# A graph block on one core: results, last rows and the last x after the last FFN

## The chip, the cores and the metric

One core of one Trainium2 chip runs the kernel. The metric is the device time of one execution in microseconds; the times before are the median of three runs. One further execution was profiled, and all rows below come from it.

## The reference, cut to what matters

128 x 64 nodes with 256 features each (8192 rows of x) pass two residual blocks. `adj` holds 0/1 edges of 128 graphs of 64 nodes.

```
h = relu(layernorm(x))
for l in 0..2:                       # three layers
    scores = si[:, :, None] + sj[:, None, :] + attn_b[l]   # si, sj: h @ attn_w halves
    scores = leaky(scores, 0.2); masked by adj + eye; attn = softmax(scores)
    u = layernorm(h + attn @ h) * g1 + beta1
    ff = gelu(u @ W1 + b1) @ W2 + b2
    h = layernorm(u + ff) * g2 + beta2
x = x + h
h = relu(layernorm(x))
out = x + h + h @ (weights[0] + weights[1]).T + bias[adj].sum(over neighbours)
```

The last line is what this text calls the map: relu-normed rows times a 256 x 256 matrix, plus counts of labels times the bias table, plus x.

## The kernel before, in words

The rows are cut into 16 groups of 512 (4 tiles of 128 rows, 8 graphs). A unit is one group in one layer, 48 in all; `ORDER` (L62) fixes by hand which group's unit comes when. Each unit has an index j, and the last four units, 44 to 47, are the third layer of groups 12 to 15. For each j from -3 to 50 every engine runs its own `body(j)`, most of it as eight steps c = 0 to 7, one for each chunk of the FFN's 1024 hidden features. In `body(j)` TensorE runs the FFN of unit j (`now`), while softmax and the first layernorm are made for units ahead (w = j + 1, s = j + 2, e = j + 3), and what comes behind an FFN is made for units behind: v = j - 1, a2 = j - 2, a3 = j - 3. From j = 48 on there is no `now`: the FFNs are over, and only the work behind them is left. Engines run their instructions in program order and meet at semaphores; no planner is involved.

What lies behind the last layer of a group g, by its unit's distance:

- In j = unit + 1 (v ends). SP loads x of the group again (`x_again`, L429) once x2 of the group before is whole, then the transposed adjacency (L432) once its tile is free. GpSimd adds beta2 to `x_again` (L513), makes rstd and shift of the last layernorm for a2 (L485, L487) and of y for v, and then makes x of the group, tile by tile: multiply by g2 (L549), add `x_again` (L553), into `x2[g % 2]`. Because x2 has two buffers, it first waits for both results of group g - 2 (L546). VectorE makes y (L767) and its statistics at c = 3, ScalarE norms y at c = 5 (L634).
- In j = unit + 2 (a2 ends). VectorE takes the statistics of x2 at c = 1, after a wait for all four tiles (L751). GpSimd makes rstd and shift. ScalarE makes relu-norm of four tiles (`last_n`, L650), then r_hi, its f16 copy, in one instruction (L654); at c = 2 while an FFN runs, else at c = 6. VectorE makes r_lo, the f16 rest (L799), at c = 4, else at c = 7. It casts the adjacency (L806) and makes eight one-hot tiles of labels (L810) at c = 5 and 6. SP waits for r_lo and for the maps of the group before (one `rt` tile), and issues two DMA transposes of four tiles each, r_hi and r_lo (L444, L445; recorded as L365). TensorE counts labels from the one-hots at c = 7 (L1007).
- In j = unit + 3 (a3 ends). ScalarE copies the counts (L606). TensorE makes the maps, tiles 0 and 1 at c = 4, tiles 2 and 3 at c = 5 (L992, L994), once both transposes are there (L983). VectorE makes result i at c = 6 + i (L835): map plus x2 for two tiles. At c = 7 r_lo of a2, where no FFN runs, stands ahead of result 1. SP stores each result (L450).

At j = 48 these three are groups 15, 14 and 13; at j = 49 they are none, 15 and 14; at j = 50 only 15 is left.

Of the kernel before, what the change touches and what calls it, by code (L numbers as in the profile page):

```python
# [32 lines left out]
ALU = mybir.AluOpType  # L33
ACT = mybir.ActivationFunctionType
# [8 lines left out]
L = 3  # L43
LABELS = 16
LO = 32
R = 4
# [70 lines left out]
def gnn_block(nc, x, adj, adjt_g, attn_w, attn_b, w1, b1, w2, b2, g1, g1_row, beta1, beta1_row, g2, beta2, wl, lab, out):  # L117
# [7 lines left out]
    with ctx:  # L125
# [183 lines left out]
        x_again_ready = sem("x_again_ready")  # L309
        last_stats = sem("last_stats")  # L310
# [6 lines left out]
        rt_in = sem("rt_in")  # L317
# [27 lines left out]

        def part(k):

            return slice(k * (C // K), (k + 1) * (C // K))
# [6 lines left out]

        def wait(eng, semaphore, value):

            if not isinstance(value, int) or value > 0:
                eng.wait_ge(semaphore, value)

        @block.sync
        def _(sp):
            def turn(to, of, done):

                sp.dma_start_transpose(to.rearrange("p r k i -> p (r k) i"), of[:, :, :].rearrange("p r d -> p (r d)")).then_inc(done, 16)  # L365
# [31 lines left out]
            def body(j):  # L397
                e, w, v, a2, a3 = (Unit(j + i) for i in (3, 1, -1, -2, -3))
# [34 lines left out]
                if w.there():  # L433

                    sp.wait_ge(h_hi_ready, w.done(1, 1))
                    wait(sp, hidden, upto(v, C))
                    turn(ht[w.j % 2][:, 0, :, :, :], h_hi, ht_in)
                    sp.wait_ge(h_lo_ready, w.done(1, 1))
                    turn(ht[w.j % 2][:, 1, :, :, :], h_lo, ht_in)
                if a2.ends():  # L440
                    g = a2.group()
                    sp.wait_ge(r_lo_ready, g + 1)
                    wait(sp, mapped, g * 2)
                    turn(rt[:, 0, :, :, :], r_hi, rt_in)  # L444
                    turn(rt[:, 1, :, :, :], r_lo, rt_in)  # L445
# [11 lines left out]
        def _(pool):  # L457
# [31 lines left out]
            def body(j):  # L489
# [47 lines left out]
                if v.there():  # L537
# [9 lines left out]
                    for r in range(R):  # L547
                        pool.wait_ge(xn_ready, v.done(R, r + 1))
# [9 lines left out]
        def _(act):  # L558
# [21 lines left out]
            def body(j):  # L580
                a3, a2, v, now, w, s, e = (Unit(j + i) for i in (-3, -2, -1, 0, 1, 2, 3))
                for c in range(C):
# [61 lines left out]
                    if c == (2 if now.there() else 6) and a2.ends():  # L644

                        g = a2.group()
                        act.wait_ge(last_rstd, g * 2 + 2)
                        wait(act, r_lo_ready, g)
                        for r in range(R):
                            nc.scalar.activation(last_n[:, r, :], x2[a2.group() % 2][:, r, :], ACT.Relu, bias=shift[:, LN_LAST, r:r + 1],  # L650
                                                 scale=rstd[:, LN_LAST, r:r + 1]).then_inc(last_norm, 1)
                        act.wait_ge(last_norm, g * R + R)
                        wait(act, rt_in, g * 32)
                        nc.scalar.activation(r_hi[:, :, :], last_n, ACT.Copy).then_inc(r_hi_ready, 1)  # L654
# [15 lines left out]
        def _(dve):  # L670
# [59 lines left out]
            def body(j):  # L730
                a3, a2, v, now, w, s, e = (Unit(j + i) for i in (-3, -2, -1, 0, 1, 2, 3))
                for c in range(C):
# [16 lines left out]
                    if last_step:  # L749

                        dve.wait_ge(x_ready, a2.done(R, R))  # L751
                        statistics(LN_LAST, x2[a2.group() % 2], last_stats)
# [42 lines left out]
                    if c == (4 if now.there() else 7) and a2.ends():  # L795
                        g = a2.group()
                        wait(dve, rt_in, g * 32)
                        dve.wait_ge(r_hi_ready, g + 1)
                        nc.vector.tensor_tensor(r_lo[:, :, :], last_n, r_hi[:, :, :], ALU.subtract).then_inc(r_lo_ready, 1)  # L799
# [29 lines left out]
                    if c in (6, 7) and a3.ends():  # L829

                        g = a3.group()
                        i = c - 6
# [4 lines left out]
                                                       op0=ALU.mult, op1=ALU.add).then_inc(result_ready, 1)  # L837
                    coming = Unit(MEASURED_IN.get(j, -1)) if c == 7 else e
# [60 lines left out]
        def _(pe):  # L899
# [36 lines left out]
            def body(j):  # L936
                a3, a2, v, now, w, s, e = (Unit(j + i) for i in (-3, -2, -1, 0, 1, 2, 3))
                for c in range(C):
# [41 lines left out]
                    if c in (4, 5) and a3.ends():  # L980
                        g = a3.group()

                        pe.wait_ge(rt_in, g * 32 + 32)  # L983
# [79 lines left out]
```

## Time and profile before

| | us |
|---|---|
| median of 3 runs (lowest, highest) | 1408.85 (1407.24, 1411.49) |
| the profiled execution | 1411.37 |
| its span, first to last instruction | 1409.6 |
| TensorE matmuls busy | 1299.6 |
| VectorE busy | 1172.4 |
| ScalarE busy | 990.1 |
| GpSimd busy | 883.2 |
| mean granted TensorE clock | 0.991 |

The span is the time between the first and the last instruction of the profiled execution. An engine's busy time is the sum of the spans of its compute instructions; waiting, semaphores and DMA issues do not count. TensorE's matmuls overlap each other, so its busy share is not its share of peak. The granted clock is a share of full speed.

### The profile page before, as it was taken

What the parts mean: (1) busy time and instruction counts of PE and PEld (TensorE: products, weight loads), DVE (VectorE), ACT (ScalarE), POOL (GpSimd) and SP (SyncE); (2) the same over time, 40 slices, a digit from 0 to 9 for tenths busy, and PEclk for the clock granted to TensorE, in tenths of its full rate; (3) what the DMA queues carried; (4) which work ended last, traced back from release to release, by engine and by line L of the source; (5) the groups of instructions that cost most, each with busy time, mean ns of one, the idle gap of its engine ahead of it and who ended that gap; (6) DMA issues with size and microseconds to landing.
All of it is one profiled execution on the core that took longest, in us unless ns stands there. A gap on an engine that the chain in (4) does not pass through costs nothing.

```text
span 1409.6 us, 25037 instructions
## 1 busy us (share of the span) xinstructions
PE 1299.6 (92%) x8496; PEld 888.1 (63%) x8496; DVE 1172.4 (83%) x3352; ACT 990.1 (70%) x1613; POOL 883.2 (63%) x1157
## 2 busy tenths in 40 slices
PE   5899999998989999899998989999898999999894
PEld 4566666665656766576675657667565666776562
DVE  5788988889888988888979888898989879788563
ACT  3576877866777677768776776777678677767642
POOL 2455775766576657765775776577567666657742
PEclk9999999999999999999999999999999999999997
DMA  8121211212132223220312222022222112202223
GB/s 269 20 60 31 35 46 30 50 39 68 35 68 65 53 46 71 47 57 16 70 48 46 64 54 57 17 61 75 45 57 45 43 27 38 38 16 53 53 70 80
DMA packets 177487, 76.25 MB, mean 54 GB/s; under 512 B 145968, under 2 KB 173648, under 8 KB 177360
## 3 DMA queue, kind: packets, MB, share of 16 engines
q1 hardware_dynamic: 177360, 74.66, 23.2%
q8 instruction: 67, 1.10, 0.3%
q14 instruction: 60, 0.49, 0.1%
HBM read 32.69 MB, written 8.39 MB: 29 GB/s over the span
## 4 chain that ended last, share of the span: by engine, by line
PE 46%; DVE 22%; ACT 14%; issue 7%; POOL 7%; DMA 2%; SPq 0%; ACTq 0%; DVEq 0%; POOLq 0%
PE ps_f L927 17%; PE ps_h L914 17%; DVE dots_junk L745 4%; DVE act_lo L861 4%; PE ps_a L970 3%; PE ps_a L992 3%; DVE stage L810 3%; ACT ps_h L597 3%; ACT y L634 2%; DVE stats L718 2%; PE ps_a L1007 2%; PE ps_t L953 2%; POOL rstd L485 2%; DVE stats L759 2%; ACT h_hi L621 1%
## 5 line engine op out<-in xcount | busy, mean ns | idle before, releaser
L914 PE MATMUL ps_h<-ht,w_hi 128*128 128x512 f16 x1536 | 459.2, 381 | 40.1 <-DVE act_lo L861 34.9
L597 ACT ACTIVATE ps_h<-ps_h,b_f 128x512 f32<-128x512 f32 x384 | 253.1, 659 | 286.7 <-PE ps_h L914 286.0
L927 PE MATMUL ps_f<-w_hi,act_hi 128*128 128x256 f16 x1536 | 419.5, 273 | 10.4 <-DVE y L767 10.4
L927 PE MATMUL ps_f<-w_hi,act_lo 128*128 128x256 f16 x1536 | 419.1, 273 | 0.0
L927 PE MATMUL ps_f<-w_lo,act_hi 128*128 128x256 f16 x1536 | 419.1, 273 | 0.0
L861 DVE SCALAR_TENSOR_TENSOR act_lo<-ps_h,act_hi 128x512 f16<-128x512 f32 x384 | 262.2, 685 | 88.6 <-ACT act_hi L601 84.7
L914 PE MATMUL ps_h<-ht,w_lo 128*128 128x512 f16 x768 | 292.1, 380 | 0.0
L526 POOL TENSOR_TENSOR hb<-h,g_r 128x256 f32<-128x256 f32 x192 | 156.0, 844 | 196.4 <-ACT h L615 196.4
L485 POOL TENSOR_TENSOR rstd<-var,half 128x4 f32<-128x4 f32 x128 | 172.1, 1344 | 135.4 <-DVE neg_mean L728 135.4
L914 PEld LDWEIGHTS ps_h<-ht,w_hi 128*128 128x128 f16 x1536 | 146.1, 98 | 152.4 <-DVE act_lo L861 46.8
L601 ACT ACTIVATE act_hi<-ps_h 128x512 f16<-128x512 f32 x384 | 229.3, 597 | 12.2
L927 PEld LDWEIGHTS ps_f<-w_hi,act_hi 128*128 128x128 f16 x1536 | 150.4, 98 | 65.0 <-issue 24.2
L927 PEld LDWEIGHTS ps_f<-w_lo,act_hi 128*128 128x128 f16 x1536 | 150.5, 98 | 46.7 <-issue 0.3
L927 PEld LDWEIGHTS ps_f<-w_hi,act_lo 128*128 128x128 f16 x1536 | 150.4, 98 | 17.6
L533 POOL TENSOR_TENSOR hb<-hb,c_r 128x256 f32<-128x256 f32 x192 | 152.9, 826 | 0.2
L914 PEld LDWEIGHTS ps_h<-ht,w_lo 128*128 128x128 f16 x768 | 75.4, 98 | 91.3 <-issue 1.3
L745 DVE CUSTOM_DVE_ANT_0 dots_junk<-xs,attn_r,attn_b_r 128x256 f32<-128x256 f32 x192 | 127.9, 666 | 2.5 <-POOL xs L553 2.3
L745 DVE CUSTOM_DVE_ANT_0 dots_junk<-xs,attn_r 128x256 f32<-128x256 f32 x192 | 118.8, 619 | 0.0
L549 POOL TENSOR_TENSOR xs<-y,g_r 128x256 f32<-128x256 f32 x128 | 109.2, 853 | 0.0
L634 ACT ACTIVATE y<-y,shift,rstd 128x256 f32<-128x256 f32 x192 | 99.1, 590 | 11.2 <-POOL shift L487 11.2
L553 POOL TENSOR_TENSOR xs<-xs,beta_r 128x256 f32<-128x256 f32 x128 | 99.4, 777 | 10.0
L767 DVE SCALAR_TENSOR_TENSOR y<-ps_f,hb 128x512 f32<-128x512 f32 x96 | 61.7, 684 | 46.0 <-PE ps_f L927 46.0
(99 smaller groups left out, 1950.1 us busy)
## 6 DMA issues: line engine op xcount, KB each, us to landing
x_in<-in_x SPq DMA_DIRECT2D x16, 512.0 KB, 4.2
stage<-in_x SPq DMA_DIRECT2D x16, 512.0 KB, 4.5
out<-stage SPq DMA_DIRECT2D x32, 256.0 KB, 2.2
stage<-in_w SPq DMA_DIRECT2D x6, 1024.0 KB, 9.1
adjt_in<-in_adj_t SPq DMA_DIRECT2D x32, 128.0 KB, 4.2
adj_in<-in_adj SPq DMA_DIRECT2D x16, 128.0 KB, 2.7
attn_r<-in_attn_w SPq DMA_DIRECT2D x1, 768.0 KB, 5.1
ht<-h_hi SPq DMA_TRANSPOSE x48, 3.2
```

The source lines that it names most:

```text
L485: nc.gpsimd.tensor_tensor(rstd[:, ln, :], var[:, ln, :], half[:, :], ALU.pow).then_inc(done, 1)
L526: nc.gpsimd.tensor_tensor(hb[w.j % 2][:, r, :], h[:, r, :], g1_r[:, w.p, :], ALU.mult).then_inc(hg_ready, 1)
L533: nc.gpsimd.tensor_tensor(hb[w.j % 2][:, r, :], hb[w.j % 2][:, r, :], c1_r[:, w.p, :], ALU.add).then_inc(hb_ready, 1)
L549: nc.gpsimd.tensor_tensor(to[:, r, :], xn[:, r, :], g2_r[:, v.p, :], ALU.mult).then_inc(xg_ready, 1)
L553: nc.gpsimd.tensor_tensor(to[:, r, :], to[:, r, :], rest(r), ALU.add).then_inc(x_ready, 1)
L597: nc.scalar.activation(held[:, :], held[:, :], ACT.Gelu, bias=b1_f[:, now.p, c:c + 1], scale=1.0 / (SA * SW)).then_inc(act_ready, 1)
L601: nc.scalar.activation(act_hi[:, c % RING, :], held[:, :], ACT.Copy, scale=SA).then_inc(act_hi_ready, 1)
L634: nc.scalar.activation(xn[:, r, :], y[:, r, :], ACT.Identity, bias=shift[:, LN_Y, r:r + 1], scale=rstd[:, LN_Y, r:r + 1]).then_inc(xn_read ...
L745: nc.vector.tensor_tensor_reduce(dots_junk[:, i, :], xs[X_OF[s.j]][:, r, :], attn_r[:, s.p, i, :], 1.0 / SA, attn_b_r[:, s.p:s.p + 1] if i ...
L861: nc.vector.scalar_tensor_tensor(out=act_lo[:, chunk % RING, :], in0=ps_h[(of.j * C + chunk) % HELD][:, :], scalar=SA, in1=act_hi[:, chunk ...
L914: mm = nc.tensor.matmul(ps_h[(v.j * C + c) % HELD][:, :], a[:, v.p, k, c * P:(c + 1) * P], ht[v.j % 2][:, b, :, k, :], start=(k == 0 and n ...
L927: mm = nc.tensor.matmul(ps_f[r // 2][:, r % 2, :], a[:, c % RING, r * P:(r + 1) * P], b[:, v.p, c, :], start=(c == 0 and r % 2 == 0 and n ...
```

## The change

While no FFN runs (j = 48 to 50): both results of a3 are made at c = 6, ahead of r_lo of a2; the relu-norm, r_hi, r_lo and the transposes go by halves of two tiles, so that four transposes are issued where two were, each after a wait for its own half; the maps of tiles 0 and 1 wait for the first half's transposes only (a second semaphore, `rt_in[0]`). For the last group (unit 47) tiles 2 and 3 of x are made by VectorE at c = 6 of j = 48, tiles 0 and 1 by GpSimd as before. In every group the statistics of x2 wait per tile, SP waits for r_hi alone ahead of the first transpose, and ScalarE waits for the old transposes ahead of the relu-norm instead of ahead of r_hi.

```diff
@@ -307,6 +307,8 @@
         x_ready = sem("x_ready")
 
         x_again_ready = sem("x_again_ready")
+        xg_last = sem("xg_last")
+        x_last = sem("x_last")
         last_stats = sem("last_stats")
         last_mv = sem("last_mv")
         last_var = sem("last_var")
@@ -314,7 +316,7 @@
         last_norm = sem("last_norm")
         r_hi_ready = sem("r_hi_ready")
         r_lo_ready = sem("r_lo_ready")
-        rt_in = sem("rt_in")
+        rt_in = [sem(f"rt_in{i}") for i in range(2)]
         adjt_h_ready = sem("adjt_h_ready")
         onehot_ready = sem("onehot_ready")
         counted = sem("counted")
@@ -343,6 +345,14 @@
             for j in range(-BEFORE, U + AFTER):
                 body(j)
 
+        def shared(unit):
+
+            return HALVES[1] if unit.j == U - 1 else ()
+
+        def row_parts(running):
+
+            return ((range(R), 2),) if running else ((HALVES[0], 1), (HALVES[1], 1))
+
         def part(k):
 
             return slice(k * (C // K), (k + 1) * (C // K))
@@ -352,6 +362,15 @@
             return v.done(each, each)
 
         block = ctx.enter_context(nc.Block())
+
+        def in_halves(g):
+
+            return sum(not Unit(SLOT_OF[n, L - 1] + 2).there() for n in range(g))
+
+        def turned_before(eng, g):
+
+            wait(eng, rt_in[0], in_halves(g) * 32)
+            wait(eng, rt_in[1], g * 32)
 
         def wait(eng, semaphore, value):
 
@@ -360,9 +379,9 @@
 
         @block.sync
         def _(sp):
-            def turn(to, of, done):
-
-                sp.dma_start_transpose(to.rearrange("p r k i -> p (r k) i"), of[:, :, :].rearrange("p r d -> p (r d)")).then_inc(done, 16)
+            def turn(to, of, done, inc=16):
+
+                sp.dma_start_transpose(to.rearrange("p r k i -> p (r k) i"), of.rearrange("p r d -> p (r d)")).then_inc(done, inc)
 
             def load_columns():
                 for tile, row in ((g1_c, g1), (beta1_c, beta1), (b1_c, b1)):
@@ -395,7 +414,7 @@
                     sp.dma_start(lab_f[first:first + LABELS, :], lab).then_inc(lab_in, 16)
 
             def body(j):
-                e, w, v, a2, a3 = (Unit(j + i) for i in (3, 1, -1, -2, -3))
+                e, w, now, v, a2, a3 = (Unit(j + i) for i in (3, 1, 0, -1, -2, -3))
                 coming = Unit(MEASURED_IN.get(j, -1))
                 if j == -BEFORE:
                     sp.dma_start(x_in[e.group() % 2][:, :, :], x_g[0]).then_inc(x_loaded[e.group() % 2], 16)
@@ -434,15 +453,20 @@
 
                     sp.wait_ge(h_hi_ready, w.done(1, 1))
                     wait(sp, hidden, upto(v, C))
-                    turn(ht[w.j % 2][:, 0, :, :, :], h_hi, ht_in)
+                    turn(ht[w.j % 2][:, 0, :, :, :], h_hi[:, :, :], ht_in)
                     sp.wait_ge(h_lo_ready, w.done(1, 1))
-                    turn(ht[w.j % 2][:, 1, :, :, :], h_lo, ht_in)
+                    turn(ht[w.j % 2][:, 1, :, :, :], h_lo[:, :, :], ht_in)
                 if a2.ends():
                     g = a2.group()
-                    sp.wait_ge(r_lo_ready, g + 1)
                     wait(sp, mapped, g * 2)
-                    turn(rt[:, 0, :, :, :], r_hi, rt_in)
-                    turn(rt[:, 1, :, :, :], r_lo, rt_in)
+                    done = 0
+                    for rows, n in row_parts(now.there()):
+                        tiles = slice(rows[0], rows[-1] + 1)
+                        done += n
+                        sp.wait_ge(r_hi_ready, g * 2 + done)
+                        turn(rt[:, 0, tiles, :, :], r_hi[:, tiles, :], rt_in[done - 1])
+                        sp.wait_ge(r_lo_ready, g * 2 + done)
+                        turn(rt[:, 1, tiles, :, :], r_lo[:, tiles, :], rt_in[done - 1])
                 if a3.ends():
                     g = a3.group()
                     for i in range(2):
@@ -545,6 +569,8 @@
                         to, rest = x2[v.group() % 2], lambda r: x_again[:, r, :]
                         wait(pool, result_ready, (v.group() - 1) * 2)
                     for r in range(R):
+                        if r in shared(v):
+                            continue
                         pool.wait_ge(xn_ready, v.done(R, r + 1))
                         nc.gpsimd.tensor_tensor(to[:, r, :], xn[:, r, :], g2_r[:, v.p, :], ALU.mult).then_inc(xg_ready, 1)
                         pool.wait_ge(xg_ready, v.done(R, r + 1))
@@ -645,13 +671,15 @@
 
                         g = a2.group()
                         act.wait_ge(last_rstd, g * 2 + 2)
-                        wait(act, r_lo_ready, g)
-                        for r in range(R):
-                            nc.scalar.activation(last_n[:, r, :], x2[a2.group() % 2][:, r, :], ACT.Relu, bias=shift[:, LN_LAST, r:r + 1],
-                                                 scale=rstd[:, LN_LAST, r:r + 1]).then_inc(last_norm, 1)
-                        act.wait_ge(last_norm, g * R + R)
-                        wait(act, rt_in, g * 32)
-                        nc.scalar.activation(r_hi[:, :, :], last_n, ACT.Copy).then_inc(r_hi_ready, 1)
+                        wait(act, r_lo_ready, g * 2)
+                        turned_before(act, g)
+                        for rows, n in row_parts(now.there()):
+                            for r in rows:
+                                nc.scalar.activation(last_n[:, r, :], x2[a2.group() % 2][:, r, :], ACT.Relu, bias=shift[:, LN_LAST, r:r + 1],
+                                                     scale=rstd[:, LN_LAST, r:r + 1]).then_inc(last_norm, 1)
+                            tiles = slice(rows[0], rows[-1] + 1)
+                            act.wait_ge(last_norm, g * R + rows[-1] + 1)
+                            nc.scalar.activation(r_hi[:, tiles, :], last_n[:, tiles, :], ACT.Copy).then_inc(r_hi_ready, n)
                     if c == 3 and j == -BEFORE:
                         prepare_w1(0, range(K))
                         prepare_w2(0, range(K))
@@ -748,8 +776,12 @@
                     last_step = c == 1 and a2.ends()
                     if last_step:
 
-                        dve.wait_ge(x_ready, a2.done(R, R))
-                        statistics(LN_LAST, x2[a2.group() % 2], last_stats)
+                        for r in range(R):
+                            if r in shared(a2):
+                                dve.wait_ge(x_last, r - R // 2 + 1)
+                            else:
+                                dve.wait_ge(x_ready, a2.done(R, r + 1))
+                            nc.vector.bn_stats(stats[:, LN_LAST, r, :], x2[a2.group() % 2][:, r, :]).then_inc(last_stats, 1)
                     mix_step = c == 2 and w.there()
                     if mix_step:
 
@@ -794,9 +826,13 @@
                                                        op0=ALU.mult, op1=ALU.subtract).then_inc(h_lo_ready, 1)
                     if c == (4 if now.there() else 7) and a2.ends():
                         g = a2.group()
-                        wait(dve, rt_in, g * 32)
-                        dve.wait_ge(r_hi_ready, g + 1)
-                        nc.vector.tensor_tensor(r_lo[:, :, :], last_n, r_hi[:, :, :], ALU.subtract).then_inc(r_lo_ready, 1)
+                        turned_before(dve, g)
+                        done = 0
+                        for rows, n in row_parts(now.there()):
+                            tiles = slice(rows[0], rows[-1] + 1)
+                            done += n
+                            dve.wait_ge(r_hi_ready, g * 2 + done)
+                            nc.vector.tensor_tensor(r_lo[:, tiles, :], last_n[:, tiles, :], r_hi[:, tiles, :], ALU.subtract).then_inc(r_lo_ready, n)
                     if c in (5, 6) and a2.ends():
 
                         g = a2.group()
@@ -826,15 +862,23 @@
                                                 ALU.add).then_inc(adj_f_ready, 1)
                         dve.wait_ge(adj_f_ready, n + 1)
                         nc.vector.tensor_scalar(off[e.group() % OFFS][:, :, :], adj_f[:, :, :], 0.0, MASKED, ALU.is_le, ALU.mult).then_inc(off_ready, 1)
-                    if c in (6, 7) and a3.ends():
-
+                    for i in ((c - 6,) if now.there() and c >= 6 else range(2) if not now.there() and c == 6 else ()):
+                        if not a3.ends():
+                            continue
                         g = a3.group()
-                        i = c - 6
                         wait(dve, stored[i], g * 16)
                         dve.wait_ge(mapped, g * 2 + i + 1)
                         nc.vector.scalar_tensor_tensor(out=result[:, 2 * i:2 * i + 2, :], in0=ps_a[i][:, :, :],
                                                        scalar=1.0 / (SL * SL), in1=x2[a3.group() % 2][:, 2 * i:2 * i + 2, :],
                                                        op0=ALU.mult, op1=ALU.add).then_inc(result_ready, 1)
+                    if c == 6 and v.there() and shared(v):
+                        dve.wait_ge(x_again_ready, (v.group() + 1) * R)
+                        dve.wait_ge(result_ready, (v.group() - 1) * 2)
+                        for r in shared(v):
+                            dve.wait_ge(xn_ready, v.done(R, r + 1))
+                            nc.vector.tensor_tensor(x2[v.group() % 2][:, r, :], xn[:, r, :], g2_r[:, v.p, :], ALU.mult).then_inc(xg_last, 1)
+                            dve.wait_ge(xg_last, r - R // 2 + 1)
+                            nc.vector.tensor_tensor(x2[v.group() % 2][:, r, :], x2[v.group() % 2][:, r, :], x_again[:, r, :], ALU.add).then_inc(x_last, 1)
                     coming = Unit(MEASURED_IN.get(j, -1)) if c == 7 else e
                     entry_step = c == 7 and j in MEASURED_IN and coming.there() or j == -BEFORE and c == 0
                     if entry_step:
@@ -980,7 +1024,10 @@
                     if c in (4, 5) and a3.ends():
                         g = a3.group()
 
-                        pe.wait_ge(rt_in, g * 32 + 32)
+                        if c == 4 and in_halves(g + 1) > in_halves(g):
+                            pe.wait_ge(rt_in[0], in_halves(g + 1) * 32)
+                        else:
+                            pe.wait_ge(rt_in[1], g * 32 + 32)
                         pe.wait_ge(counts_ready, g + 1)
                         wait(pe, result_ready, g * 2)
                         pe.wait_ge(wl_ready, 2)
```

## Rows read from the trace of the kernel before

**Rows 1.** The page: busy time, share of the span, instructions.
```profile
PE 1299.6 (92%) x8496; PEld 888.1 (63%) x8496; DVE 1172.4 (83%) x3352; ACT 990.1 (70%) x1613; POOL 883.2 (63%) x1157
```

**Rows 2.** Windows by stage: start:end, length, busy by engine, PEclk, DMA share, GB/s.
```profile
1340.00:1368.70 28.70, 28.70 (x207) 19.52 (x205) 16.86 (x51) 16.02 (x27) 12.16 (x18) 1.00 0.30 83
1368.70:1409.60 40.90, 20.15 (x107) 10.44 (x104) 16.61 (x48) 9.19 (x16) 11.53 (x17) 0.82 0.27 71
```

**Rows 3.** Chain of waits that ended last: start, us, what.
```profile
1374.52 6.45 issue
...
1381.01 0.73 POOL x L549
...
1387.02 1.42 DVE stats L718 x4
...
1390.71 0.03 ACT stage L650
...
1399.71 1.46 PE ps_a L992 x6
...
1405.92 0.23 PE ps_a L994
```

**Rows 4.** Timeline of VectorE: start, us, engine, line, operation, count, idle before.
```profile
1368.86 1.29 DVE L767 SCALAR_TENSOR_TENSOR y<-ps_f,hb 128x512 f32<-128x512 f32 x2 [2.61 <-PE ps_f L927]
...
1374.75 0.68 DVE L835 SCALAR_TENSOR_TENSOR stage<-ps_a,x 128x512 f32<-128x512 f32 x1
1379.10 1.23 DVE L799 TENSOR_TENSOR r_lo<-stage,r_hi 128x1024 f16<-128x1024 f32 x1 [3.68 <-ACT r_hi L654]
1380.25 0.68 DVE L835 SCALAR_TENSOR_TENSOR stage<-ps_a,x 128x512 f32<-128x512 f32 x1
```

**Rows 5.** Timelines of SP's queue and of VectorE, group 13.
```profile
1356.95 1.24 SPq L365 DMA_TRANSPOSE rt<-r_hi  x1
...
1350.58 1.23 DVE L799 TENSOR_TENSOR r_lo<-stage,r_hi 128x1024 f16<-128x1024 f32 x1 [0.50 <-ACT r_hi L654]
```

**Rows 6.** Waits over the whole span: us in sum, times, longest.
```profile
DVE stats L718 <- POOL x L553: 11.7, 3, 6.1
```

**Rows 7.** Timeline of ScalarE, groups 15 and 14.
```profile
1362.92 0.60 ACT L601 ACTIVATE act_hi<-ps_h 128x512 f16<-128x512 f32 x1
...
1373.87 2.08 ACT L634 ACTIVATE y<-y,shift,rstd 128x256 f32<-128x256 f32 x4 [9.21 <-POOL shift L487]
1375.85 2.06 ACT L650 ACTIVATE stage<-x,shift,rstd 128x256 f32<-128x256 f32 x4
```

**Rows 8.** Two-input instructions beside GpSimd and alone: timelines, and one line's durations in ns.
```profile
1281.54 0.93 DVE L745 CUSTOM_DVE_ANT_0 dots_junk<-xs,attn_r,attn_b_r 128x256 f32<-128x256 f32 x1 [0.34 <-POOL xs L553]
...
1285.60 0.47 DVE L745 CUSTOM_DVE_ANT_0 dots_junk<-xs,attn_r,attn_b_r 128x256 f32<-128x256 f32 x1
...
1283.01 0.91 POOL L549 TENSOR_TENSOR xs<-y,g_r 128x256 f32<-128x256 f32 x1
...
L793 DVE SCALAR_TENSOR_TENSOR h_lo<-h,h_hi x48: 1206/1210/1812, 47.6 to 1327.3; 128x1024 f16<-128x1024 f32 x48
```

**Rows 9.** SP's queue and data: issue of the last r_lo, and a window under it.
```profile
1396.51 1.33 SPq L365 DMA_TRANSPOSE rt<-r_lo  x1
...
1396.50:1397.00 0.50, 0.00 (x0) 0.00 (x0) 0.00 (x0) 0.00 (x0) 0.00 (x0) 1.00 1.10 215
```

**Rows 10.** TensorE's clock and last maps: windows, then its timeline.
```profile
1381.00:1381.50 0.50, 0.00 (x0) 0.00 (x0) 0.00 (x0) 0.00 (x0) 0.49 (x1) 0.96 0.00 0
...
1384.87:1388.31 3.44, 3.44 (x15) 1.69 (x15) 1.29 (x4) 0.00 (x0) 2.04 (x3) 0.50 0.24 82
...
1393.63:1398.50 4.87, 0.00 (x0) 0.00 (x0) 1.82 (x2) 0.72 (x2) 0.00 (x0) 1.00 0.44 83
...
1374.88 1.91 PE L1007 MATMUL ps_h<-stage,pick 128*48 128x512 f16 x8 [1.72 <-DVE stage L810]
...
1390.04 0.28 PE L994 MATMUL ps_a<-lab_halves,counts 48*128 48x256 f16 x1
```

## The prediction

> **What bounds the kernel now.** I read the page first, then the busy time by stretches, the chain that ended last, and the timelines of each engine over the last 40 us. The page has TensorE busy for 92% of the span [rows 1]. The stretches show where it is not: from 1340 to 1368.7 us TensorE is busy for all 28.70 us; from 1368.7 us on, after the last FFN, it is busy for 20.15 of 40.90 us, at a mean granted clock of 0.82 [rows 2]. So the body is bound by matmuls and only the tail is open. An edit in the body has to shorten a TensorE stretch to count; an edit in the tail counts when it shortens the chain.
>
> The chain of the tail [rows 3] runs: after y of group 15 is normed by ScalarE 6.45 us of nothing; GpSimd makes x tile by tile from 1381.01; VectorE's statistics start at 1387.02; GpSimd makes rstd; ScalarE starts relu-norm (L650) at 1390.71; r_hi, r_lo, two transposes; the maps of four tiles from 1399.71 to 1406.15; the last result; end 1409.6. What is empty before 1381.01? GpSimd waits until both results of group 13 are out, since x of group 15 overwrites their buffer. VectorE does the first of them at 1374.75, but the second stands behind r_lo of group 14, which waits for ScalarE's r_hi until 1379.10; it starts at 1380.25 [rows 4]. The maps of group 13 were over by then: TensorE makes the counts of group 14 after them, and those start at 1374.88 [rows 10]. So the second result waited for nothing but its place in VectorE's order.
>
> **The body: edits costed at nothing.** While an FFN runs, the results keep their places and r_hi/r_lo stay whole. SP may now issue the r_hi transpose before r_lo is there; but SP comes to it after the h transposes or the maps of the group before, e.g. at 1356.95, when r_lo (1350.58, 1.23 us) had long been ready [rows 5]: no price. ScalarE's wait for old transposes moves ahead of L650; those landed some 10 us or more earlier. VectorE's statistics wait per tile instead of for all four, worth up to three tiles (1.05 us) each time VectorE really waits. It does so three times in the run, 11.7 us in sum, of which 6.1 is the tail's [rows 6]. Of the other two, the one at 1310.7 is followed by a ScalarE chain that hangs on GpSimd and the x load, and the one at 1339.5 lies under the solid TensorE stretch. I take 0, range 0 to 1.
>
> **Step 1, x of group 15.** Both results of group 13 now follow the onehots: they start at 1374.75; two such instructions took 1.29 (the y pair of rows 4), so the buffer is free at 1376.04 and GpSimd can start at 1376.1 instead of 1381.01 (group 15's first two y tiles are there by then; four take 2.08 from 1373.87 [rows 7]). GpSimd alone needs 5.98 for four tiles (1381.01 to just before 1387.02). Now it makes two (4 instructions, 2.98) and VectorE the other two (4 instructions). Nothing in the trace is a VectorE multiply of this form, so bounds: alone, a 128x256 instruction steps about 0.4 (a custom one with two SBUF inputs: 0.47 and 0.41 when GpSimd is idle), 1.7 in sum. Beside GpSimd the same custom instruction took 0.93 and stepped 0.86, and GpSimd's took up to 0.91 instead of 0.72; a 128x1024 one of L793 takes 1.21 at best and up to 1.81 [rows 8]. I take 0.86 a step, the row with both engines on two-input work: 4 x 0.86 = 3.44, both done at 1379.5. The other end is 1377.8 for VectorE and 1379.1 for GpSimd.
>
> The Trainium skill, page "SBUF — State Buffer", section "Who interferes with whom", has a rule for this: a VectorE instruction with two SBUF inputs and a GpSimd instruction that reads SBUF exclude one another, and the later one waits for the whole of the earlier. The trace agrees that they slow each other. Taken at its word, each pair would cost 0.69 + 0.38 = 1.07, both would be done at 1380.4 and the end would be 0.8 later. It speaks against the sharing.
>
> Is the sharing worth anything, then? Without it GpSimd would end at 1382.1 and the last tile's statistic at 1382.45; with it they end at 1382.3 (below). By the slow price the sharing buys next to nothing here, and it delays r_lo of group 14, which now stands behind it. The gain is the earlier start.
>
> **Step 2, r_lo of group 14 in VectorE's way.** ScalarE, which starts L650 of group 14 at 1375.85 as before, now does two tiles (1.08), half of r_hi (0.60 by a 128x512 copy), two tiles, the other half: ready at 1377.55 and 1379.15 [rows 7]. VectorE comes at 1379.5; a half of r_lo is half of 1.23 plus its wait, 0.65: 1380.2 and 1380.85. Statistics of group 15 then start at 1380.85, against 1387.02: **6.2 us** earlier. From there to ScalarE's L650 the same instructions take the same 3.69 (1387.02 to 1390.71): 1384.54.
>
> **Step 3, transposes and maps of group 14.** A transpose of four tiles held SP 1.24 to 1.33 and landed 3.2 after its issue [rows 5, 9]; data of about 210 GB/s flow from when the issue ends, which for 128x1024 f16 is 1.25, and 0.62 is left for completion. Halving: data 0.63, completion 0.62; the issue lies between half (0.62) and whole (1.28), no row decides, I take the middle, 0.95, so 2.2 to land. Two transposes become four. r_lo's first half goes at 1380.2, then 1381.15 and 1382.1: halves landed at 1382.4 and 1384.3. ScalarE's new wait, all of group 14 landed before L650 of group 15, passes at 1384.3, just ahead of 1384.54: no cost at this price, 1.5 us if half a transpose costs as much as a whole. TensorE can start the maps of group 14 at 1382.4, 2.5 earlier than 1384.87. The clock is at its lower level then (it fell near 1381.5, 4.7 us after the last matmul): the first two tiles took 3.44 (1384.87 to 1388.31), the next two 1.96 at the upper level [rows 10]. So: 1385.85 and 1387.8.
>
> **Step 4, the new order binds once.** VectorE must now take both results of group 14 before r_lo of group 15. The second is there at 1387.8, so result to 1388.55, r_lo's first half at 1389.2, although ScalarE had r_hi's first half at 1386.2. SP could not use it before 1387.8 anyway (it waits for the maps, since there is one rt), and its r_hi issue lasts to 1388.8: price 0.4. Queued behind that result are r_lo and both transposes of it; TensorE's counts of group 15 (1.9 us) run meanwhile. Transposes: r_lo first half 1389.25, then 1390.2 and 1391.15; landed at 1391.45 and 1393.35. From L650 to the start of the maps that is 6.9, against 9.0 before (1390.71 to 1399.71): **2.1 us**.
>
> **Step 5, the last maps.** Before, four tiles took 6.44 (1399.71 to 1406.15), nearly all at the lower level: TensorE was idle from 1393.63, and the clock, still whole over the 4.87 us to 1398.5, fell there [rows 10]. Now TensorE is idle only from about 1389.8 to 1391.45, less than either of the two idle stretches after which it fell. At the upper level two tiles take 1.96: 1391.45 to 1393.4, and to 1395.35. That is 3.9, **2.5 us** less. From the last map to the end stays 3.45 (1406.15 to 1409.6): end at 1398.8.
>
> **Sum.** 6.2 + 2.1 + 2.5 = 10.8 us. The profiled run was 1411.37 us, of which the span 1409.6; it lay 2.5 above the median of the runs shown, 1408.85. 1411.37 - 10.8 = 1400.6; against the median 1408.85 - 10.8 = 1398.05, which I forecast.
>
> **Rivals.**
> *The clock stays low.* TensorE's work in the tail is sparse; the last maps may still run at the lower level. Then 6.44 from 1391.45: 1397.9, end 1401.3, gain 8.3, 1400.55. For it: the clock fell after both idle stretches. Against: it held through the 1.72 us of idle ahead of the counts at 1374.88.
> *Half a transpose costs a whole one* (1.28 issue, 3.2 to land): group 14 landed at 1386.0 delays L650 of 15; maps of 14 end 1388.8; r_lo's first half goes at 1390.25, the last lands at 1396.05, end 1401.5, gain 8.1, 1400.75.
> *Light case:* VectorE and GpSimd don't disturb each other and issues halve (0.64). r_lo's first half is ready at 1378.45 and lands at 1380.4, ahead of the clock's fall; maps of 14 end at 1384.3, r_lo of 15 goes at 1386.6, last landing 1389.8, end 1395.9: gain 13.7, 1395.15.
> *The other side, slower:* slices of a tile make the transpose's issue dear. Per half issue I above 1.5 the chain is: group 14 landed 1381.45 + 3I, maps 1.96, four issues 4I + 1.25, maps 1.96, 3.45, i.e. end at 1390.1 + 7I. It equals 1409.6 at I = 2.8, over twice the whole transpose's row; at 3.5 it ends at 1414.6, 5.0 slower, 1413.85. Nothing in the trace shows such a price, but none shows a half either.
> *No effect to be seen:* I between 2.2 and 3.4 would hide it; or the new waits cost as much elsewhere.
>
> **How the numbers follow.** Forecast 0.50; clock 0.18; whole price 0.12; light 0.11; no effect 0.05; slower 0.04. From the light case to the heavy ones with a microsecond for the median of a few runs: 1394.8 to 1402.2. 0.3% is 4.2 us, about what a measurement of this kernel can tell from no change; all four faster cases exceed it: 0.91 faster, 0.05 same, 0.04 slower.
>
> **What would show it.** Right: both results of group 13 back to back at about 1374.8; GpSimd's x at 1376.1, two tiles; statistics of group 15 near 1380.9; two-input instructions at 0.8 to 0.9 on VectorE beside GpSimd; SP's half issues; clock 1.00 in the last maps. Wrong: statistics still waiting for GpSimd past 1382; L650 waiting for a transpose; r_lo of 15 released by ScalarE rather than by the result ahead of it; last maps at 1.72 a tile; or TensorE idle appearing before 1368 us.

## The result, and the profile after

The changed kernel took 1402.65 us in the median of six runs (1399.52 to 1403.36) against 1409.9 (1407.04 to 1411.71) of the kernel before: a ratio of 0.9946, 95% interval 0.9934 to 0.9957, or 7.6 us less (6.1 to 9.3). A second comparison gave 0.995 (0.9935 to 0.9965). I had forecast 1398.05 and at most 1402.2: the direction was right, the gain of 10.8 too large, and the time lies outside the range, above it. Of the 4.6 us between forecast and median 1.05 is the base: the kernel before stood at 1408.85 in three runs and at 1409.9 in six. About half of it, 2.3, is in the sum, and the profile shows where; the rest is told at the end. The profiled execution took 1403.36 (span 1401.3) against 1411.37 (span 1409.6), 8.0 less.

Busy time of the changed kernel by stretches (start:end, length, busy by engine, PEclk, DMA share, GB/s), to be laid beside [rows 2]; the third row is the stretch of the first three tiles of group 14's maps, the fourth that of the second half of the last maps:
```profile
1340.00:1369.00 29.00, 29.00 (x208) 19.71 (x207) 16.21 (x49) 16.01 (x27) 12.33 (x18) 1.00 0.30 83
1369.00:1401.30 32.30, 18.48 (x106) 9.83 (x104) 20.17 (x54) 9.71 (x18) 8.96 (x13) 0.89 0.34 90
...
1383.02:1388.18 5.16, 5.16 (x21) 2.53 (x22) 3.34 (x12) 2.44 (x5) 1.41 (x2) 0.50 0.56 152
...
1395.00:1397.80 2.80, 2.21 (x16) 1.24 (x15) 0.69 (x1) 0.00 (x0) 0.00 (x0) 1.00 0.63 203
```
The body is as solid as before and the tail went from 40.9 to 32.3. The chain that ended last, in the tail (start, us, what):
```profile
1375.07 1.21 DVE stage L871 x2
...
1377.38 0.83 DVE x L881
...
1379.87 0.70 DVE r_lo L835 x2
1380.57 2.40 DMA rt<-r_lo
...
1383.02 1.46 PE ps_a L1039 x6
...
1388.25 0.87 PE ps_a L1039 x6
...
1390.04 1.29 DVE r_lo L835 x2
...
1391.98 1.27 SPq L384
...
1393.30 2.48 DMA rt<-r_lo
...
1395.82 0.83 PE ps_a L1039 x6
...
1397.94 0.69 DVE stage L871
```
The 6.45 us of nothing in [rows 3] are gone. But x of group 15 is no longer on this path at all: it runs over group 14, through VectorE's x instructions only because r_lo of group 14 stands behind them, then the maps of group 14, and r_lo and the transposes of group 15. The new bound is "maps of the group before, then r_lo, then SP's queue".

SP's queue, VectorE and ScalarE in the same stretch (start, us, engine, line, operation, count, idle before and what ended it):
```profile
1377.90 1.21 SPq L384 DMA_TRANSPOSE rt<-r_hi  x1
1380.57 1.19 SPq L384 DMA_TRANSPOSE rt<-r_lo  x1
1381.81 1.27 SPq L384 DMA_TRANSPOSE rt<-r_hi  x1
1383.12 1.27 SPq L384 DMA_TRANSPOSE rt<-r_lo  x1
...
1376.35 1.00 DVE L879 TENSOR_TENSOR x<-y,g_r 128x256 f32<-128x256 f32 x1
1377.38 0.83 DVE L881 TENSOR_TENSOR x<-x,stage 128x256 f32<-128x256 f32 x1
...
1381.07 1.39 DVE L784 BATCH_NORM_STATS2 stats<-x 128x6 f32<-128x256 f32 x4
...
1385.71 1.09 ACT L678 ACTIVATE stage<-x,shift,rstd 128x256 f32<-128x256 f32 x2 [5.75 <-DMA rt<-r_lo]
```
Half a transpose holds SP for 1.19 to 1.27, about as long as a whole one (1.24 to 1.33 in [rows 5, 9]). VectorE's multiply and add take 0.83 to 1.00 beside GpSimd. The relu-norm of group 15 (L678 here, L650 before) waits for group 14's transposes: its shift was there at 1384.71, so it starts 1.0 later than it could.

**A measure for the experiments.** The body before the tail ends up to 6 us earlier or later from profile to profile (the y pair of group 15 starts at 1368.86 before, 1369.10 after, and between 1364.87 and 1370.83 in the others; 1364.87 and 1370.19 belong to kernels whose body is the same code). So I compare the tail: from the start of that pair to the end of the span. It was 40.74 before, 32.20 in the changed kernel's first profile and 32.81 in its second. The forecast's own tail was 1398.8 - 1368.86 = 29.94. One disturbance is left in it: GpSimd's shift of y, and with it all of ScalarE's work, comes 5.0 after the pair in some profiles and 5.6 to 6.4 in others, by whether the reloaded x has landed first. Differences of about 1 between two tails tell nothing alone.

### The profile page after: what moved, and what is told of

Same layout as the page of the kernel before. It is cut to its first block, busy times and chain, and to the rows that moved or that the text cites. A ratio compares the mean times of both kernels' runs of the same rounds, so it can differ in the third digit from the quotient of the medians.

```text
span 1401.3 us, 25047 instructions
## 1 busy us (share of the span) xinstructions
PE 1300.2 (93%) x8496; PEld 887.9 (63%) x8496; DVE 1177.0 (84%) x3358; ACT 990.1 (71%) x1615; POOL 878.7 (63%) x1153
## 4 chain that ended last, share of the span: by engine, by line
PE 46%; DVE 22%; ACT 15%; issue 7%; POOL 6%; DMA 3%; SPq 0%; ACTq 0%; DVEq 0%; POOLq 0%
PE ps_f L971 17%; PE ps_h L958 16%; DVE dots_junk L773 4%; DVE act_lo L905 4%; PE ps_a L1014 3%; ACT ps_h L623 3%; PE ps_a L1039 3%; DVE stage L846 3%; ACT y L660 3%; PE ps_a L1054 2%; PE ps_t L997 2%; ACT h_hi L647 2%; ACT L623 2%; ACT L655 2%; DVE stats L791 2%
```

## The experiments

| | tail, us | ratio to before, 95% interval |
|---|---|---|
| results ahead, alone | 39.38 | 0.9991 (0.9981 to 1.0) |
| halves, alone | 35.00 | 0.9971 (0.9959 to 0.9984) |
| changed kernel without the sharing | 32.63 | 0.9949 (0.9936 to 0.9962) |
| changed kernel again | 32.81 | 0.995 (0.9935 to 0.9965) |
| one transpose a half | 33.75 | 0.9943 (0.993 to 0.9957) |
| 24 unused matmuls | 32.83 | 0.9936 (0.9924 to 0.9949) |
| one transpose a tile | 43.11 | 1.0015 (1.0006 to 1.0024) |
| one a half, no sharing, 24 matmuls | 33.15 | 0.9945 (0.9932 to 0.9957) |
| 48 and 20 unused matmuls | 30.83 | 0.9935 (0.992 to 0.995) |
| two rt tiles | 33.23 | 0.9946 (0.9933 to 0.9958) |
| two rt tiles, r_lo first | 31.67 | 0.9945 (0.9932 to 0.9959) |
| two rt tiles, r_lo first, 48 and 20 matmuls | 30.75 | 0.9928 (0.9916 to 0.9941) |

**Results ahead, alone.** Edit to the kernel before:
```diff
-                    if c in (6, 7) and a3.ends():
...
-                        i = c - 6
+                    for i in ((c - 6,) if now.there() and c >= 6 else range(2) if not now.there() and c == 6 else ()):
...
```


> The kernel before, with one edit: while no FFN runs both results of a3 are made at c = 6, ahead of r_lo. Transposes stay whole, GpSimd makes all of the last x. Theory A (the earlier start of the last x is the main gain, each transpose instruction costs SP 1.2 us whatever its size): x of group 15 from 1376.1 to 1382.1, statistics at 1382.1 instead of 1387.0, L650 at 1385.8; maps of group 14 stay at 1384.9 to 1390.3, so r_lo of group 15 now waits for them until 1391.0 instead of starting at 1393.97; last landing 1396.7; with the clock at its upper level in the last maps the span ends at 1404.1 (gain 5.5), at the lower one at 1406.5 (gain 3). Rival (the halves carry the gain, the results do nothing): gain under 1.


Measured: nothing clear of noise by time, 1.4 off the tail, of which 1.0 is that the clock rose halfway through the last maps (5.4 instead of 6.4). GpSimd does start x 4.9 earlier (7.25 after the y pair instead of 12.15) and L650 of group 15 3.9 earlier, but group 14's maps come no earlier (here even 1.4 later, as y's shift was 1.3 late), and r_lo of group 15 now stands behind the result they give. VectorE's timeline:
```profile
1387.42 0.69 DVE L835 SCALAR_TENSOR_TENSOR stage<-ps_a,x 128x512 f32<-128x512 f32 x1 [2.09 <-PE ps_a L994]
1390.60 0.69 DVE L835 SCALAR_TENSOR_TENSOR stage<-ps_a,x 128x512 f32<-128x512 f32 x1 [2.49 <-PE ps_a L994]
1391.20 1.22 DVE L799 TENSOR_TENSOR r_lo<-stage,r_hi 128x1024 f16<-128x1024 f32 x1
```
r_hi had been ready since 1387.55. 24.78 after the y pair against 25.11: the wait removed came back as this one. Both theories' numbers missed; the rival's "nothing" was nearer.

**Halves, alone.** The changed kernel with `shared` returning `()` and the old places of the results:
```diff
-                    for i in ((c - 6,) if now.there() and c >= 6 else range(2) if not now.there() and c == 6 else ()):
+                    for i in ((c - 6,) if c >= 6 else ()):
```


> The changed kernel without the sharing and with the results at c = 6 and 7 as before, so only the halves are left. Theory A: r_lo of group 14 in halves lets go of the second result at about 1380.6 and of GpSimd at 1380.7, 0.3 earlier than before; group 14's transposes land early (1381.5 and 1384.1); for group 15 r_lo's halves and four transposes run from 1392.1, last landing 1398.4; span about 1404 (gain 5.7) if the clock is up in the last maps, 1406.5 if not. Rival (four issues of 1.2 us cost what the overlap gives): gain under 2.


Measured: 5.7 off the tail, 4.1 us by time; the halves (with the finer waits that go with them) carry most of the gain. Some 1.8 of the 5.7 is that the last maps ran at the upper clock level (4.6 instead of 6.4). Theory A's tail (1404 - 1368.9 = 35.1) held, though group 14's maps started at 14.3 and not at 12.7. The two parts together take 8.1 off (the next run), 1.0 more than 1.4 + 5.7. That the early x pays more once group 14's maps come early too would fit, but a difference of 1.0 does not show it.

**Without the sharing, and the change again.**
```diff
-            return HALVES[1] if unit.j == U - 1 else ()
+            return ()
```


> The changed kernel, with the last x made by GpSimd alone (the statistics still wait per tile). Theory A: the sharing costs time, because r_lo of group 14 stands behind VectorE's four x instructions. Without it r_lo's first half is ready at about 1378.5 instead of 1380.5, its transposes land at about 1381.5, close to the clock's fall, maps of group 14 end at about 1386 instead of 1389.3; statistics end at about 1382.7 instead of 1382.45; span near 1398 instead of 1401.3, so 3 us faster than the changed kernel (ratio to the kernel before about 0.992). Rival B (my forecast's bookkeeping: the sharing is worth about nothing): span within 0.5 of the changed kernel. Rival C (the sharing pays as meant): 1 to 2 us slower than the changed kernel.

> The changed kernel once more, on the same chip as the others, for the comparison: ratio 0.9946 as measured before, span near 1401, half transposes again 1.2 us of SP each.


Measured: no difference, 0.9949 against 0.995, tails 32.63 and 32.81. Theory A fell: r_lo's first half does come 0.9 earlier (10.16 against 11.02), but its transpose stands behind the 1.2 us issue of r_hi's and goes only 0.34 earlier (11.39 against 11.73). Rival B, the forecast's bookkeeping, holds: GpSimd alone ends x 14.2 after the y pair and the statistics end 0.9 later than with sharing, but the relu-norm of group 15 (L678) starts at 16.92 against 16.87, since in the changed kernel it waits for group 14's transposes.

**One transpose a half.** r_hi and r_lo lie side by side by tile, SP issues one instruction for a half of both:
```diff
-        r_hi = sb("r_hi", [P, R, D], F16)
-        r_lo = sb("r_lo", [P, R, D], F16)
+        r_both = sb("r_both", [P, R, 2, D], F16)
+        r_hi, r_lo = r_both[:, :, 0, :], r_both[:, :, 1, :]
...
```


> The changed kernel with r_hi and r_lo of a tile side by side in one buffer, so that a half (two tiles, both parts) goes in one DMA transpose of 1024 columns after r_lo, two instructions a group instead of four. I count from the start of the y pair of group 15 to the end of the span: 40.7 before, 32.2 and 32.8 in the changed kernel's two profiles. Theory A (the issue costs SP 1.2 us whatever the size, and data 1.25 per 1024 columns): issue again 1.24 to 1.33, landing 3.2 after issue; maps of group 14 start 0.8 later than in the changed kernel, the last landing comes 4.5 instead of 5.0 after group 15's first r_lo transpose; in sum 0.2 shorter to 0.3 longer than the changed kernel. Rival (the issue goes by columns): the issue takes 2.4, and the tail is 1.5 longer.


Measured: two issues in 2.61, so 1.3 each for twice the columns: the rival's 2.4 is out. The tail was 0.9 to 1.6 longer than the changed kernel's two, more than told, since the last maps ran their first two tiles at the lower clock.

**One transpose a tile.**
```diff
-                        turn(rt[:, 0, tiles, :, :], r_hi[:, tiles, :], rt_in[done - 1])
+                        for one in ([tiles] if now.there() else [slice(r, r + 1) for r in rows]):
+                            turn(rt[:, 0, one, :, :], r_hi[:, one, :], rt_in[done - 1])
...
```


> The changed kernel with each half's transposes cut into one per tile, so eight instructions a group in the tail instead of four (two before), all else alike. Theory A (fixed issue): each again holds SP for about 1.2 us; group 14 lands 5 us later and holds up L650 of group 15, group 15's chain grows by about 6 us: tail 42 to 44, as long as or longer than before (40.7). Rival (a part goes by size that the halves did not show): issues of 0.6 to 0.9 and a tail of 34 to 37.


Measured: tail 43.11, as Theory A told. The lines of `rt` (count: duration ns min/median/max, first and last start) and the time to landing:
```profile
L384 SPq DMA_TRANSPOSE rt<-r_hi x8: 1174/1242/1247, 1377.5 to 1398.7; - x8
L384 SPq DMA_TRANSPOSE rt<-r_lo x8: 1239/1244/1247, 1380.0 to 1401.3; - x8
...
DMA to landing us min/median/max: 2.3/2.3/2.4
```
A transpose of 256 columns holds SP for 1.24 in the median, where one of 512 takes 1.19 to 1.27 and one of 1024 1.24 to 1.33; only the time to landing goes with size: 2.3, 2.4 to 2.5, 3.2. This is the price that the forecast put at 0.95 for a half.

**24 unused matmuls** behind the counts of group 14, their output in a free bank:
```diff
+                        if j == U:
+                            pe.wait_ge(y_ready, U * 2)
+                            for _ in range(24):
+                                nc.tensor.matmul(ps_f[0][:, 0, :], act_hi[:, 0, 0:P], w2_hi[:, 0, 0, :], start=True, stop=True)
```


> The changed kernel with 24 matmuls (128x256, results not used) behind the counts of group 14, which keep TensorE busy for some 2.6 us of the 6 us in which it waits for group 14's first transposes. Theory A (my term for the clock): the maps of group 14 run at the upper level, 3.9 to 4.5 for four tiles instead of 6.3, r_lo of group 15 starts 1.8 earlier, tail 30.4 to 31.0 against 32.2 to 32.8, ratio to the kernel before about 0.9935. Rival B (the level doesn't depend on this bit of work): the maps take 6.3 again, tail unchanged. Rival C (the maps are not on the path, x and r_hi of group 15 are): the maps run faster and the tail is unchanged.


Windows of this run, over group 14's maps, up to the last maps, their first two tiles, and the rest:
```profile
1378.80:1383.30 4.50, 4.48 (x22) 2.35 (x23) 3.35 (x12) 1.76 (x4) 1.41 (x2) 0.62 0.64 175
1383.30:1389.00 5.70, 3.64 (x22) 1.84 (x22) 1.90 (x4) 2.16 (x4) 0.00 (x0) 1.00 0.35 69
1389.00:1390.60 1.60, 1.56 (x8) 0.67 (x8) 0.00 (x0) 0.00 (x0) 0.00 (x0) 0.67 0.42 82
1390.60:1397.70 7.10, 3.50 (x14) 1.66 (x14) 1.38 (x2) 0.00 (x0) 0.00 (x0) 0.50 0.46 150
```
Group 14's maps took 5.4 instead of 6.3, r_lo of group 15 started 0.84 earlier, and then the clock was down in the last two tiles. The tail was unchanged: gained and given back. By time it was 0.9936 against 0.9946 and 0.995; the intervals overlap.

**48 and 20 unused matmuls**, behind both counts.
```diff
+                        if j >= U:
+                            for _ in range(48 if j == U else 20):
...
```


> The changed kernel with 48 unused matmuls behind the counts of group 14 and 20 behind those of group 15, so that TensorE is busy through nearly all of both waits for transposes. Times from the start of the y pair of group 15. Theory A (of my miss of 2.3 us some 0.9 was the clock in group 14's maps, and the 24 matmuls of the run before only moved the low stretch into the last maps): clock 1.00 to the end, maps of group 14 13.95 to 18.4, r_lo of group 15 at 19.2, last landing 24.9, tail 30.3 against 32.2 and 32.8. Rival (low stretches come whatever TensorE does in its waits): a low stretch somewhere in 10 to 29, tail 32 or more.


Window from the counts of group 14 to the end of the last maps:
```profile
1372.00:1394.50 22.50, 19.26 (x140) 12.79 (x140) 14.27 (x35) 9.71 (x18) 5.37 (x8) 1.00 0.40 101
```
The clock stays at its upper level throughout, and the tail is 30.83, 1.4 to 2.0 shorter, where 30.3 was told. The maps of group 14 took 4.6 instead of 6.3, with a wait for the second half's landing among them.

**One transpose a half, no sharing, 24 matmuls.** Only the three edits above at once.


> One transpose a half, no sharing of the last x (GpSimd makes all of it) and 24 unused matmuls behind the counts of group 14. Theory A: none of the three is worth much alone, but together they let r_lo's first half of group 14 go to its transpose at 1378.5, land at 1381.7, and the maps run at the upper level and end at 1386; group 15's first transpose at 1387.5 to 1388, last landing 1392, tail 28.5 to 30, ratio about 0.992. Rival (x of group 15, finished by GpSimd alone at about 1382.5, is the bound): tail 31 or more, no better than the warm kernel with sharing.


Tail 33.15: Theory A fell. The one transpose of r_lo's first half waits for r_lo and then lands 3.2 later, maps of group 14 start at 14.1 as ever, and the last maps again met a low clock.

**Two rt tiles**, transposes in the order r_hi, r_hi, r_lo, r_lo; and **r_lo first** at j = 49.
```diff
...
-                    wait(sp, mapped, g * 2)
+                    wait(sp, mapped, (g - 1) * 2)
...
-                    for i in ((c - 6,) if now.there() and c >= 6 else range(2) if not now.there() and c == 6 else ()):
+                    for i in ((c - 6,) if now.there() and c >= 6 else range(2) if not now.there() and c == (7 if j == U + 1 else 6) else ()):
```


> The changed kernel with a second rt tile, so that SP waits for the maps of two groups before instead of one, and with the transposes in the order r_hi, r_hi, r_lo, r_lo. Theory A (the fixed 1.2 us of SP per transpose is on the path, since all four stand behind the maps of group 14): both r_hi of group 15 go at 18 to 20.5, ahead of r_lo; only r_lo's two follow r_lo's first half, last landing 25.4 instead of 26.7, tail 30.9 to 31.5 (2 us less a low clock in the last maps, if one comes: 1.5 more). Rival (the issues hide behind r_lo and the landing): tail unchanged at 32.2 to 32.8.

> As the one with two rt tiles, and at j = 49 r_lo of group 15 goes ahead of both results of group 14, as before the change. Theory A (with two rt tiles the order of the change, results first, costs what the maps of group 14 take: r_lo waits from 18 to 20.9 for them): r_lo at 18.3 and 19.4, its transposes from 20.3, last landing 24.0, tail 29.5 with the clock up, 31 with a low stretch in the last maps. Rival (results first costs 0.4 as in the forecast): tail as in the run with two rt tiles.


Two rt tiles alone gave nothing: 33.23. In group 14 the new order puts r_lo's first half behind both r_hi (12.42 instead of 11.47), its maps start 1.0 later, r_lo of group 15 is not earlier (21.13), and what two issues save at the end went to a low clock in the last maps. With r_lo first it starts at 18.21 and the tail is 31.67, not 29.5. What came instead, in the chain of that run:
```profile
1392.54 1.84 PE ps_h L1053 x8
1394.37 0.73 issue
1395.10 0.81 PE ps_a L1038 x6
```
The last maps wait for TensorE's counts of group 15 (L1053) and ScalarE's copy of them, which ended at 1395.00; r_lo's first half had landed before. The counts stand behind group 14's maps, at low clock in this run.

**Two rt tiles, r_lo first, and the 48 and 20 matmuls** together, no further edit.


> Two rt tiles, r_lo first at j = 49, and the 48 and 20 unused matmuls. Theory A (the clock and the issues add up): clock 1.00 throughout, tail 28.5 to 29.5, ratio to the kernel before 0.9920. Rival (x of group 15 and the statistics bound it and neither matters): tail 31 or more.


The lowest ratio, 0.9928, 10.2 us less than before; its interval (up to 0.9941) still overlaps those of the change (from 0.9934 and 0.9935). Its tail of 30.75 missed the 28.5 to 29.5 told. SP's queue shows why:
```profile
1386.84 3.21 SPq L384 DMA_TRANSPOSE rt<-r_hi  x2
1390.10 2.58 SPq L384 DMA_TRANSPOSE rt<-r_lo  x2
```
r_lo's first half was ready at 1387.59, 18.24 after the y pair, but in this order both r_hi go first, the second after a wait for its own half, and r_lo's transposes start only at 20.75.

## Why the prediction missed

**What held.** Both results of group 13 back to back and x at 7.24 after the y pair (forecast 1376.1 - 1368.86 = 7.24). The price of two-input instructions beside GpSimd: 0.83 to 1.00 against 0.86, and statistics at 11.97 against 11.99. The Trainium skill's rule on the page "SBUF — State Buffer", section "Who interferes with whom", that such instructions exclude one another, agrees in direction; at its word it gave 0.8 more than was measured. The sharing is worth nothing that these runs can tell, as the sum had it. The results-first order binds at j = 49, as told, and the body kept its time.

**What held by luck.** The last maps ran at the upper level in both profiles of the changed kernel. Step 5 gave as reason that TensorE's idle stretch ahead of them was shorter than those after which the clock had fallen. It was 2.06 us; but with 24 unused matmuls it was 2.06 too and with two rt tiles 2.05, and in both the clock fell within the last maps. The forecast's other argument, that the clock held through the 1.72 us of idle ahead of the counts, does not carry either: in the changed kernel's second profile it fell from 1.00 to 0.50 near 1376.9, inside those same counts. TensorE's timeline, then the windows at the fall (after them the clock is 0.50):
```profile
1376.26 3.06 PE L1054 MATMUL ps_h<-stage,pick 128*48 128x512 f16 x8 [1.76 <-DVE stage L846]
...
1376.19:1376.69 0.50, 0.43 (x2) 0.23 (x3) 0.50 (x2) 0.13 (x1) 0.25 (x2) 1.00 0.54 201
1376.69:1377.19 0.50, 0.50 (x3) 0.27 (x2) 0.50 (x2) 0.50 (x2) 0.00 (x0) 0.66 0.00 0
```

**What failed in step 3, in the order of the chain** (all from the y pair, forecast against measured):
- Step 3, the price of half a transpose. I took 0.95 for the issue, between 0.62 and 1.28, and 2.2 to land; it is 1.19 to 1.27 and 2.40 to 2.48. Group 14's maps start at 13.92 instead of 13.54 (0.38, of which 0.13 is r_lo), and the maps of group 15's second half start 5.07 after r_lo's first issue instead of 4.10 (0.97). The runs with one transpose a tile and one a half show it as a price per instruction. The rival that priced a half as a whole had the right issue; only its 3.2 landing was wrong.
- Step 3 again, the clock in group 14's maps. I let it rise after two tiles, as in [rows 10]; it rose at 1388.2, after three, and the four took 6.31 instead of 5.40 (0.9). The 48 and 20 matmuls bear out that these microseconds are on the path: the tail fell by 1.4 to 2.0.
- Together 0.38 + 0.91 + 0.97 = 2.26, the difference between 32.20 and 29.94.

A sign that the prediction had named for being wrong came with it: the relu-norm of group 15 waited for group 14's transposes, which step 3 had put at no cost. It waited 1.0, but not on the path: r_hi's first half was ready at 1387.46, and r_lo waited for the result of group 14 until 1390.04.

**What the sum credited wrongly.** Step 1 said that the gain is the earlier start of x, and the sum gave it 6.2. The statistics of group 15 did start 6.2 earlier after the y pair (11.97 against 18.16), but the time did not come from there. The results ahead alone took 1.4 off the tail; beside the halves they took 2.4 (35.00 against 32.63, the runs without and with them); the halves alone took 5.7. The changed kernel's chain runs over group 14's transposes and maps. The terms of the sum add up along x of group 15, and that path was no longer the one that ended last.

**Where the range failed.** The median missed by 1402.65 - 1398.05 = 4.60. Of this 2.26 is the tail, 0.24 the later y pair (1369.10 against 1368.86), 0.29 what the profiled execution took outside its span (2.06 against 1.77), 1.05 the base, and 0.76 that the medians differ by 7.25 where the two profiled executions differ by 8.01. With the tail's miss alone the time would have been 1400.3, with the base 1401.4, both inside the range. What took it out is the scatter between runs and between profile and median, for which the range had about a microsecond. Nor could the number have chosen a rival: the one with the low clock gives a tail of 32.4, the one with the whole price 32.6, and 32.20 and 32.81 were measured. The trace shows a part of each, the clock in group 14's maps instead of the last ones.

**Open.** Why the clock's low stretches fall where they do. In the changed kernel's second profile and in the one without sharing the clock fell already 6.7 us after the y pair, in the first at 12.5. In the first TensorE's last matmul had ended 4.6 before, in the other two it had been idle for 1.7 to 1.8 and was at work again. I can say what a low stretch cost, not when it comes. Nor did I try the changed kernel without halves, so the sharing's worth beside whole transposes is not known.

## What to carry to other kernels

Count what DMA transposes cost their issuing queue by the instruction, not by the byte: here it was 1.2 to 1.3 us each from 256 to 1024 columns. Cutting them in two, together with r_lo and the maps behind, gained 5.7 in the tail; cutting them again lost 10.3 or more, which was the whole gain and more. When a wait is removed at the end of a program, follow the group ahead of it as well as the one released: here the released work ran into the maps of the group before. A term that comes true need not be the gain: look whether it is still on the chain. And give the range room for the base and for the distance between a profile and the median.

## What the runs showed that I had not expected

- The issue of a transpose from SBUF took SP 1.2 to 1.3 us for 256, 512 and 1024 columns alike.
- In the run with 24 unused matmuls group 14's maps took 0.9 less and the clock was down some 10 us later, in the last maps. In the run with 48 and 20 it stayed at 1.00 through both.
- A result for group 15 waited for the store of group 14's from the same buffer, which SP issues behind the four transposes of group 15:
```profile
1396.99 0.69 DVE L871 SCALAR_TENSOR_TENSOR stage<-ps_a,x 128x512 f32<-128x512 f32 x1 [5.66 <-DMA out<-stage]
```
It ended 0.3 before the path needed VectorE, so had the maps ended more than 0.3 earlier it would have been the bound.
